# Bias rows on ScalarE's queue, weights on SyncE's in order of need, the norm row spread by a product, and twelve dummy products ahead of the first projection

## The chip, the cores and the metric

The kernel runs on all eight cores of one Trainium2 chip. Each core computes half of the query rows of one of four sequences. The time is the device time in microseconds of the slowest core; the cores don't exchange anything.

## The reference

One transformer layer on x of 4 x 512 x 256: attention with 16 query heads and 4 key and value heads of 128, then a feed-forward net with ternary weights.

```python
q = (x @ w_q + b_q).reshape(b, t, 16, 128)
kv = (x @ w_down + b_down) @ w_up + b_up            # latent of 64
k, v = the halves of kv, 4 heads each
q, k = apply_rotary(rmsnorm(q, qn_w)), apply_rotary(rmsnorm(k, kn_w))
s = q[head 0, :64] . k[head 0, :64], causal          # selection
sel = (top 64 keys of each row by s) | diagonal, causal
scores = tanh(q . k / sqrt(128) / 30) * 30 + alibi + (0 where sel, else -inf)
y = softmax(scores) @ v
y = y * sigmoid(y @ gate_w + gate_b)
h = layernorm(x + y @ w_o + b_o)
out = layernorm(h + gelu(h @ ternary(w1).T + b1) @ ternary(w2).T + b2)
```

ternary(w) rounds w / mean(abs(w)) to -1, 0 or 1.

## The kernel before

The program is written engine by engine. Each engine has a list of small steps in a fixed order, and semaphores join them; the order of the lists was written out by hand (or by a planner) and nothing is rescheduled at run time. Each core holds 256 query rows and 512 keys.

**Units.** Queries and keys are projected in 13 units (UNITS): unit 0 is query head 0 (q0), unit 1 the keys of head 0, units 2 and 3 the queries of heads 1 to 3, and then for each other key head one key unit and two query units. Each unit goes through project (TensorE), measure (ScalarE, sums of squares), mean_square and root (GpSimd), copy_unit (ScalarE), rotated_cos, rotated_sin and rotated_sum (VectorE or GpSimd), unit_scaled, turn (TensorE, transposes) and store_unit (ScalarE). A f32 product runs as two passes, and the trace lists each pass. Products recorded through the helper mm all carry line 503.

**The start.** SyncE's queue loads x for the keys with w_down (two parts), the trigonometric tables, and w_up. ScalarE's queue loads the bias columns (L847), the norm weights, broadcast to all 128 partitions (L848), and x for the queries with the query weights of head 0 (L849). VectorE splits the biases in a high and a low part (bias_parts, L925 and L928). SyncE waits for that split (L473), then issues four transfers that put the bias columns as rows: the query biases into brow_q, which lies in the tile h_hi_lo (L477), and the key and value biases into wB (L478). Behind these it issues the rest of the query weights, the constants, the gate weights, w_o and the residual rows. TensorE's list begins with keep_busy(6), which is six products of ones with ones whose result is never read, then latent (x @ w_down), keep_busy(6) again, and project(0). In project(0) the first bias product waits for brow_in. project(1) needs the latent as stored by ScalarE (store_latent) and VectorE (latent_low), the split of w_up (up_high, up_low) and the bias rows in wB. VectorE builds the rope tables (table_rows, L945) from the trigonometric tables and the norm weights, of which signs has turned half the columns.

**Selection.** Once units 0 and 1 are turned and stored, selection_scores gives the scores of head 0, store_selection (L981, L984) moves them to SBUF, and 16 rounds per tile of 128 rows find the top 64 (taken, L994 and L996). VectorE works on this alone for some 20 us, while TensorE projects the other units and computes scores of the first heads. The mask then goes into the distances (L1020), and biased(0) (L1029) starts the softmax of head 0. From there on the heads follow each other: scores, values, turn_y, gate, output, and then the feed-forward net (first, second).

## Time and profile before

| what | value |
| --- | --- |
| median of three runs | 133.39 us (132.95 to 133.76) |
| profiled execution, time | 132.6 us |
| its span on the slowest core (core 4) | 130.4 us |
| spans of the eight cores | 126.8 to 130.4 us |
| TensorE busy | 117.8 us (90%) |
| VectorE busy | 90.8 us (70%) |
| ScalarE busy | 76.3 us (59%) |
| GpSimd busy | 62.3 us (48%) |
| moved by DMA | 10.81 MB |

The span runs from a core's first to its last instruction; the time of the execution holds 2.2 us beside it. The profile page shows the slowest core in 40 slices of 3.26 us each. In its lines TensorE's granted clock, written in tenths of the full 2.4 GHz, is below full in slices 3 to 7, and full from slice 8 on but for the last. "Granted clock" of a stretch is the mean over it. The engines are PE (TensorE), PEld (its weight loads), DVE (VectorE), ACT (ScalarE), POOL (GpSimd) and SP (SyncE); a q behind a name is the engine's sequencer.

### The profile page before, as it was taken

The numbers are of one execution on the slowest core, as the hardware profiler recorded it, in microseconds if no ns is written. First come the engines' busy times: TensorE is split into PE (matmuls) and PEld (weight loads), VectorE is DVE, ScalarE is ACT, GpSimd is POOL, SyncE is SP. The second block draws the span as 40 slices with busy tenths as digits, with TensorE's granted clock in tenths as the row PEclk, the third lists the DMA queues.
The fourth block names the chain that finished last, engine by engine and source line by source line (L and its number), as shares of the span: only waits on it lengthen the run. The fifth ranks groups of instructions, "written<-read, shape, count | busy, mean of one in ns | idle before, by whom it ended". The sixth has DMA issues, their size and how long they took to land.

```text
span 130.4 us, 2295 instructions; the slowest of 8 cores (126.8 to 130.4 us)
## 1 busy us (share of the span) xinstructions
PE 117.8 (90%) x711; PEld 98.8 (76%) x711; DVE 90.8 (70%) x235; ACT 76.3 (59%) x226; POOL 62.3 (48%) x73
## 2 busy tenths in 40 slices
PE   6668599999999888999999999999999999989940
PEld 6236566746759465999988989999999898869930
DVE  5104855099999999999577758692895963469951
ACT  3110633859799649788698758855445642526401
POOL 8300085799999887785399543017114400030020
PEclk9977756999999999999999999999999999999995
DMA  4999999995000000790000000000000000000002
GB/s 90 183 250 291 351 247 324 304 314 204 5 0 3 0 0 0 266 380 3 0 3 3 5 0 0 0 5 0 0 0 0 0 5 0 0 0 0 0 5 80
DMA packets 3899, 10.81 MB, mean 83 GB/s; under 512 B 1328, under 2 KB 1840, under 8 KB 3376
## 3 DMA queue, kind: packets, MB, share of 16 engines
q1 hardware_dynamic: 3456, 9.99, 24.4%
q10 hardware_dynamic: 432, 0.68, 2.6%
q8 instruction: 6, 0.10, 0.3%
q14 instruction: 5, 0.04, 0.1%
HBM read 10.38 MB, written 0.26 MB: 82 GB/s over the span
## 4 chain that ended last, share of the span: by engine, by line
PE 56%; DVE 19%; issue 10%; DMA 9%; SPq 1%; ACT 1%; POOL 1%; POOLq 1%; DVEq 0%
PE psum L503 49%; DVE sel_work L996 7%; DVE top L994 6%; DMA h_hi_lo<-biases_hi_lo 6%; PE psum L584 3%; PE psum L669 3%; DMA bias_columns<-in_small 3%; DVE softcapped L1029 1%; SPq L478 1%; POOL ln_rstd L1219 1%; DVE bn_stats L1101 1%; DVE rotation_terms L436 1%; DVE sel_work L981 1%; POOLq L128 1%; DVE distance L1020 1%
## 5 line engine op out<-in xcount | busy, mean ns | idle before, releaser
L503 PE MATMUL psum<-V_and_twos,probs 128*128 128x129 f32 x192 | 24.2, 276 | 0.0
L503 PEld LDWEIGHTS psum<-V_and_twos,probs 128*128 128x128 f32 x192 | 23.0, 192 | 0.7 <-ACT probs L818 0.4
L448 POOL TENSOR_TENSOR rotated<-rotation_terms 128x512 f32<-128x512 f32 (+2 forms) x12 | 14.6, 1217 | 10.8 <-issue 7.6
L503 PE MATMUL psum<-x_queries_T_and_w_q 128*128 128x512 f32 (+2 forms) x40 | 18.3, 587 | 0.7 <-DMA x_queries_T_and_w_q<-in_x_wq 0.6
L503 PE MATMUL psum<-w_o,y_gated 128*128 128x256 f32 x64 | 16.5, 382 | 0.0
L763 ACT ACTIVATE squares<-psum 128x128 bf16<-128x128 f32 x48 | 12.7, 298 | 6.2 <-PE psum L503 6.2
L1029 DVE SCALAR_TENSOR_TENSOR softcapped<-distance,softcapped 128x640 f32<-128x640 f32 x16 | 13.9, 882 | 1.5 <-ACT softcapped L809 1.5
L1200 POOL TENSOR_TENSOR rstd<-mean_squares,minus_half 128x4 f32<-128x4 f32 (+2 forms) x13 | 14.5, 1114 | 0.7
L1214 POOL TENSOR_SCALAR rope_tables<-x_queries_T_and_w_q,w_half_scale 128x512 f32<-128x512 f32 x4 | 7.0, 1740 | 16.1 <-DVE w_half_scale L1048 11.8
L503 PEld LDWEIGHTS psum<-x_queries_T_and_w_q 128*128 128x128 f32 x40 | 8.0, 224 | 7.0 <-issue 4.6
L503 PE MATMUL psum<-qT_hi_lo,kT_hi_lo 128*128 128x512 f32 (+3 forms) x72 | 12.9, 328 | 0.0
L818 ACT ACTIVATE probs<-softcapped 128x640 f32<-128x640 f32 x16 | 11.6, 736 | 2.0 <-DVE softcapped L1029 1.7
L503 PEld LDWEIGHTS psum<-w_o,y_gated 128*128 128x128 f32 x64 | 11.3, 190 | 1.4 <-DVE y_gated L1092 0.3
L503 PEld LDWEIGHTS psum<-qT_hi_lo,kT_hi_lo 128*128 128x128 f32 x72 | 11.3, 188 | 1.2 <-issue 0.2
L1219 POOL TENSOR_TENSOR ln_rstd<-ln_var,minus_half 128x2 f32<-128x2 f32 x2 | 1.9, 925 | 20.9 <-DVE ln_var L1109 20.9
L503 PEld LDWEIGHTS psum<-ones_square 128*128 128x128 f32 x56 | 9.2, 248 | 2.2 <-DVE ones_square L917 1.0
L763 ACT ACTIVATION_READ_ACCUMULATOR squares<-psum 128x1 f32 x48 | 10.8, 230 | 0.0
L1194 POOL TENSOR_SCALAR mean_squares<-sum_squares 128x4 f32<-128x4 f32 (+2 forms) x13 | 3.1, 239 | 15.1 <-ACT squares L763 14.3
L503 PE MATMUL psum<-ones_square 128*128 128x128 f32 x56 | 9.3, 334 | 1.0 <-DVE ones_square L917 1.0
L503 PE MATMUL psum<-y_T,gate_w 128*128 128x256 f32 x32 | 9.8, 387 | 0.0
L996 DVE MATCH_REPLACE8 sel_work<-top,sel_work 128x256 f32<-128x256 f32 (+1 forms) x16 | 8.6, 542 | 0.0
L994 DVE MAX8 top<-sel_work 128x8 f32<-128x256 f32 (+1 forms) x16 | 8.4, 552 | 0.2
(114 smaller groups left out, 248.6 us busy)
## 6 DMA issues: line engine op xcount, KB each, us to landing
w_o<-in_w_o SPq DMA_DIRECT2D x1, 2048.0 KB, 18.3
x_queries_T_and_w_q<-in_w SPq DMA_DIRECT2D x2, 1024.0 KB, 7.7
x_queries_T_and_w_q<-in_x_wq SPq DMA_DIRECT2D x3, 512.0 KB, 8.6
gate_w<-in_gate_w SPq DMA_DIRECT2D x1, 1024.0 KB, 11.9
x_keys_T_and_w_down<-in_x_down SPq DMA_DIRECT2D x2, 320.0 KB, 4.8
w_up_twice<-in_w_up SPq DMA_DIRECT2D x1, 512.0 KB, 11.5
softcapped<-in_trig SPq DMA_DIRECT2D x1, 384.0 KB, 9.7
x_queries_T_and_w_q<-in_x_wq ACTq DMA_DIRECT2D x1, 384.0 KB, 10.5
```

What stands on the lines that cost most here:

```text
L448: ops.tensor_tensor(s, rot[:, i % 2, 0, 0:HD * n], rot[:, i % 2, 1, 0:HD * n], ALU.add).then_inc(added[i], 1)
L503: return pe.matmul(o, lhsT, rhs, start=start, stop=stop, skip_group_check=True)
L584: m = pe.transpose(o, qn[:, i % 2, HD * n:HD * (n + 1)], ident)
L669: m = pe.transpose(yT_ps[:, P * j:P * (j + 1)], yq[:, s % 2, j, :], ident)
L763: m = nc.scalar.activation(sq[:, i % 2, HD * n:HD * (n + 1)], unit_psum(i)[:, HD * n:HD * (n + 1)], ACT.Square, accum_out=ssq[:, i, n:n + 1])
L818: nc.scalar.activation(live(pr[:, s % 2, :]), halves(capped_head(s)), ACT.Exp, scale=SOFTCAP).then_inc(probs_done, 1)
L994: nc.vector.max(top8[:, j, :], v).then_inc(topk_link[j], 1)
L996: nc.vector.match_replace(v, top8[:, j, :], v, TAKEN).then_inc(topk_link[j], 1)
L1029: nc.vector.scalar_tensor_tensor(v, D[:].rearrange("p (k c) -> p k c", c=STEP), -slope(s) / SOFTCAP, v, ALU.mult, ALU.add).then_inc(biased ...
L1200: nc.gpsimd.tensor_tensor(rstd[:, i, 0:n], msq[:, i, 0:n], mhalf[:, 0:n], ALU.pow).then_inc(rstd_done, 1)
L1214: nc.gpsimd.tensor_scalar(below[:, 0, :], wraw[:, i, o], wscale[:, 2 + i:3 + i], None, ALU.is_lt).then_inc(compared, 1)
L1219: nc.gpsimd.tensor_tensor(lnr[:, n, :], lnv[:, n, :], mhalf[:, 0:NQT], ALU.pow).then_inc(lnr_done, 1)
```

## The change

The change has these parts:

- The norm weights come as one row of 2 KB into partition 0 of w_o's tile. VectorE turns the signs there, and TensorE spreads the row over all partitions by a product with a row of ones (spread_norms) into PSUM bank 6, from where table_rows reads it.
- All weights go on SyncE's queue: x_down, the first head of w_up (64 KB), the query weights of head 0 with x, the trigonometric tables, the next query weights, the constants, the rest of w_up, and so on. w_o waits for spread_norms, since the row lies in its tile.
- The bias rows are issued on ScalarE's queue, in the order key and value, query, layer. ScalarE does a Copy of one column first.
- TensorE runs keep_busy(12) in place of keep_busy(6) ahead of project(0).
- The semaphores of the cosine and sine terms are joined to one, and halve_gate_bias comes later.
- The lists of all five engines are in a new order.

The diff, cut to its core (the order lists are shown up to the softmax of the first heads):

```diff
-        nw = work[:, 0:4 * HD]
+        nrow = wo[0:1, :, :].rearrange("p h d -> p (h d)")[:, 0:4 * HD]
...
+        nw = ps[:, 6, :]
...
-            eng.wait_ge(cos_done[i], 1)
-            eng.wait_ge(sin_done[i], 2)
+            eng.wait_ge(terms_done[i], 3)
...
-            sp.dma_start(trig_in.rearrange("p c n h -> p (c n h)"), trig).then_inc(trig_loaded, 16)
-            sp.dma_start(wup[:], w_up).then_inc(wup_in, 16)
-
-            sp.wait_ge(bias_split, 1)
-            sp.wait_ge(setup_pool, 3)
-            sp.wait_ge(setup_dve, 2)
-            for part in range(2):
-                sp.dma_start(brow_q[part:part + 1, :].bitcast(F32), bhl[:, part, 0:NQ // P].bitcast(F32)).then_inc(brow_in, 16)
-                sp.dma_start(wB[LATENT + part:LATENT + part + 1, :].bitcast(F32), bhl[:, part, BC:].bitcast(F32)).then_inc(bup_in, 16)
-            for i in range(1, 5):
-                at = slice(KD * TQ + WQ_AT[i], KD * TQ + WQ_AT[i + 1])
+            sp.dma_start(wup[:, 0:HD], w_up[:, 0:HD]).then_inc(wup_in[0], 16)
+            for i in range(5):
+                at = slice(KD * TQ + WQ_AT[i] if i else 0, KD * TQ + WQ_AT[i + 1])
                 sp.dma_start(xwq[:, at], x_wq[:, at]).then_inc(wq_in[i], 16)
+                if i == 0:
+                    sp.dma_start(trig_in.rearrange("p c n h -> p (c n h)"), trig).then_inc(trig_loaded, 16)
                 if i == 1:
                     sp.dma_start(con[:, 0:C_OFFDIAG], table[:, 0:C_OFFDIAG]).then_inc(con_in, 16)
-            for part in range(2):
-                sp.dma_start(brow[part:part + 1, :].bitcast(F32), bhl[:, part, NQ // P:BC].bitcast(F32)).then_inc(layer_bias_in, 16)
+                    sp.dma_start(wup[:, HD:], w_up[:, HD:]).then_inc(wup_in[1], 16)
             sp.dma_start(con[:, C_OFFDIAG:C_END], table[:, C_OFFDIAG:C_END]).then_inc(offdiag_in, 16)
             sp.dma_start(D[:], dist).then_inc(D_in, 16)
             sp.dma_start(gw[:], gate_w).then_inc(gw_in, 16)
+            sp.wait_ge(nw_spread, 1)
             sp.dma_start(wo[:], w_o).then_inc(wo_in, 16)
...
+            def spread_norms():
+
+                pe.wait_ge(nw_signed, 2)
+                mm(nw, ones[0:1, :], nrow, True, True).then_inc(nw_spread, 1)
...
+                if i == 1:
+                    pe.wait_ge(key_tables, 4)
+                    pe.wait_ge(row_tables, 4)
...
-            keep_busy(6); latent(); keep_busy(6); project(0); project(1); project(2); project(3); keep_busy(4); turn(0)
-            project(4); turn(1); values_of(0); selection_scores(0); selection_scores(1); project(5); project(6)
-            values_of(1); scores(0); project(7); turn(2); turn(3); values_of(2); project(8); project(9); scores(1)
...
+            keep_busy(6); latent(0); latent(1); spread_norms(); keep_busy(12); project(0); project(1); project(2)
+            project(3); keep_busy(4); turn(0); project(4); turn(1); values_of(0); selection_scores(0); selection_scores(1)
+            project(5); project(6); scores(0); values_of(1); turn(2); project(7); turn(3); project(8); values_of(2)
...
             act.dma_start(cols[:], small).then_inc(cols_in, 16)
-            act.dma_start(nw, norm_w.partition_broadcast(P)).then_inc(nw_loaded, 16)
-            act.dma_start(xwq[:, 0:KD * TQ + WQ_AT[1]], x_wq[:, 0:KD * TQ + WQ_AT[1]]).then_inc(wq_in[0], 16)
+            act.dma_start(nrow, norm_w.unsqueeze(0)).then_inc(norm_row_in, 16)
+            act.wait_ge(setup_dve, 1)
+            nc.scalar.activation(warm[:], ones[:, 0:1], ACT.Copy)
+            act.wait_ge(bias_split, 1)
+            act.wait_ge(setup_pool, 3)
+            act.wait_ge(setup_dve, 2)
+            for part in range(2):
+                act.dma_start(wB[LATENT + part:LATENT + part + 1, :].bitcast(F32), bhl[:, part, BC:].bitcast(F32)).then_inc(bup_in, 16)
+            for part in range(2):
+                act.dma_start(brow_q[part:part + 1, :].bitcast(F32), bhl[:, part, 0:NQ // P].bitcast(F32)).then_inc(brow_in, 16)
+            for part in range(2):
+                act.dma_start(brow[part:part + 1, :].bitcast(F32), bhl[:, part, NQ // P:BC].bitcast(F32)).then_inc(layer_bias_in, 16)
...
-            halve_gate_bias(); store_latent(0); up_high(); store_latent(1); measure(0); measure(1); measure(2); measure(3)
...
+            store_latent(0); store_latent(1); measure(0); measure(1); up_high(); measure(2); measure(3); store_unit(0)
+            copy_unit(2); store_unit(1); measure(4); copy_unit(3); store_values(0); copy_unit(4); measure(5); measure(6)
...
-                dve.wait_ge(nw_signed, 2)
+                dve.wait_ge(nw_spread, 1)
                 dve.wait_ge(trig_loaded, 16)
...
-            bias_parts(0); bias_parts(1); signs(1); signs(3); table_rows(KEY_COS, 0); table_rows(ROW_COS, 0)
-            table_rows(ROW_COS, 1); table_rows(ROW_SIN, 0); table_rows(ROW_SIN, 1); latent_low(); up_high()
-            table_rows(KEY_COS, 1); table_rows(KEY_SIN, 0); up_low(); up_low_rest(); table_rows(KEY_SIN, 1)
...
-            not_selected(1); rotated_sin(dve, nc.vector, 7, 0); not_selected(0); own_kept(0); own_kept(1); distances(0)
...
+            signs(1); bias_parts(0); bias_parts(1); signs(3); latent_low(); table_rows(ROW_COS, 0); up_high(); up_low()
+            table_rows(KEY_COS, 0); table_rows(ROW_COS, 1); table_rows(ROW_SIN, 0); table_rows(KEY_COS, 1)
+            table_rows(KEY_SIN, 0); table_rows(KEY_SIN, 1); table_rows(ROW_SIN, 1); rotated_sin(dve, nc.vector, 0, 0)
+            rotated_sin(dve, nc.vector, 0, 1); rotated_cos(dve, nc.vector, 0); rotated_sin(dve, nc.vector, 1, 0)
+            rotated_sin(dve, nc.vector, 1, 1); rotated_cos(dve, nc.vector, 1); up_low_rest(); rotated_sum(dve, nc.vector, 1)
...
-            mean_square(0); root(0); rotated_sum(pool, nc.gpsimd, 0); unit_scaled(pool, nc.gpsimd, 0); mean_square(1)
...
+            mean_square(0); rotated_sum(pool, nc.gpsimd, 0); root(0); mean_square(1); unit_scaled(pool, nc.gpsimd, 0)
...
```

## Rows read from the trace of the kernel before

**Rows 1.** Spans and mean granted clock of three of the eight cores.

```profile
core 0: 126.8 us, clock 0.995
core 4: 130.4 us, clock 0.949
core 5: 128.1 us, clock 0.994
```

**Rows 2.** Chain that ended last, core 4: start us, us, what.

```profile
0.73 3.42 DMA bias_columns<-in_small
...
4.63 0.51 SPq L477
...
5.18 1.22 SPq L478
...
6.44 7.88 DMA h_hi_lo<-biases_hi_lo
```

**Rows 3.** Timeline, first bias product on cores 0, 5, 4: start, us [idle before].

```profile
13.25 0.33 PE L503 MATMUL psum<-h_hi_lo,ones_r 128*128 128x128 f32 x1 [0.50 <-DMA h_hi_lo<-biases_hi_lo]
...
14.49 0.33 PE L503 MATMUL psum<-h_hi_lo,ones_r 128*128 128x128 f32 x1 [0.46 <-DMA h_hi_lo<-biases_hi_lo]
...
14.36 0.33 PE L503 MATMUL psum<-h_hi_lo,ones_r 128*128 128x128 f32 x1 [1.40 <-DMA h_hi_lo<-biases_hi_lo]
```

**Rows 4.** Timeline, VectorE's first selection operation on cores 0 and 4.

```profile
22.55 0.42 DVE L981 TENSOR_TENSOR sel_work<-psum,constants 128x256 f32<-128x256 f32 x1 [2.90 <-PE psum L503]
...
26.27 0.42 DVE L981 TENSOR_TENSOR sel_work<-psum,constants 128x256 f32<-128x256 f32 x1 [4.80 <-PE psum L503]
```

**Rows 5.** Stretches, core 4: busy us (count) by engine, PEclk, DMA share, GB/s.

```profile
5.00:7.00 2.00, 0.35 (x1) 0.00 (x0) 0.00 (x0) 0.00 (x0) 0.00 (x0) 1.00 0.84 120
15.00:21.00 6.00, 6.00 (x19) 4.48 (x18) 4.34 (x11) 2.58 (x19) 3.41 (x6) 0.50 1.01 274
```

**Rows 6.** Timeline, TensorE on cores 0 (two), 4 (two) and 1.

```profile
7.26 2.07 PE L503 MATMUL psum<-x_keys_T_and_w_down 128*128 128x512 f32 x2 [0.71 <-DMA x_keys_T_and_w_down<-in_x_down]
...
9.13 2.77 PE L503 MATMUL psum<-ones_square 128*128 128x128 f32 x12
...
7.57 1.80 PE L503 MATMUL psum<-x_keys_T_and_w_down 128*128 128x512 f32 x2 [2.22 <-DMA x_keys_T_and_w_down<-in_x_down]
...
22.28 1.05 PE L503 MATMUL psum<-ones_square 128*128 128x128 f32 x8
...
9.72 2.08 PE L503 MATMUL psum<-x_keys_T_and_w_down 128*128 128x512 f32 x2 [3.77 <-DMA x_keys_T_and_w_down<-in_x_down]
```

**Rows 7.** Stretches, core 0, columns as in rows 5.

```profile
22.50:42.00 19.50, 18.93 (x84) 12.12 (x82) 19.00 (x55) 15.76 (x78) 18.66 (x25) 1.00 0.35 120
42.00:50.00 8.00, 6.97 (x46) 5.34 (x47) 7.78 (x18) 5.56 (x17) 6.66 (x8) 1.00 0.25 84
50.00:109.50 59.50, 59.48 (x411) 54.79 (x411) 42.17 (x98) 40.28 (x86) 24.73 (x21) 1.00 0.06 25
```

**Rows 8.** DMA issues, core 4: KB each, median us from issue to landing.

```profile
sel_work<-in_norm_w ACTq DMA_DIRECT2D x1, 256.0 KB, 7.0
...
h_hi_lo<-biases_hi_lo SPq DMA_DIRECT2D x2, 8.0 KB, 8.1
...
bias_columns<-in_small ACTq DMA_DIRECT2D x1, 26.5 KB, 3.4
```

**Rows 9.** The page's slices of 3.26 us, core 4: what the DMA engines moved.

```profile
GB/s 90 183 250 291 351 247 324 304 314 204 5 0 3 0 0 0 266 380 3 0 3 3 5 0 0 0 5 0 0 0 0 0 5 0 0 0 0 0 5 80
```

**Rows 10.** Stretches, cores 4 and 1, columns as in rows 5.

```profile
11.00:12.00 1.00, 0.69 (x5) 0.50 (x3) 0.57 (x3) 0.00 (x0) 0.00 (x0) 0.85 1.11 278
...
15.00:16.00 1.00, 1.00 (x10) 1.00 (x8) 1.00 (x3) 0.66 (x2) 0.00 (x0) 0.74 1.01 333
```

**Rows 11.** Timeline, core 0: GpSimd's third root, VectorE's rest of w_up.

```profile
19.20 1.16 POOL L1200 TENSOR_TENSOR rstd<-mean_squares,minus_half 128x3 f32<-128x3 f32 x1
...
13.69 1.07 DVE L967 TENSOR_TENSOR w_up_lo_bias<-w_up_twice,w_up_hi_hi 64x896 fp32r<-64x896 f32 x1
```

More of the change, by code:

```diff
@@ L261, in layer_program @@
         xk_in = [sem(f"xk_in{k}") for k in range(KD)]
-        wup_in = sem("wup_in")
+        wup_in = [sem(f"wup_in{i}") for i in range(2)]
         cols_in = sem("cols_in")
@@ L267, in layer_program @@
         trig_loaded = sem("trig_loaded")
[L268 removed]
+        norm_row_in = sem("norm_row_in")
+        nw_spread = sem("nw_spread")
         nw_signed = sem("nw_signed")
@@ L290, in layer_program @@
         rstd_done = sem("rstd_done")
-        cos_done = [sem(f"cos_done{i}") for i in range(NU)]
-        sin_done = [sem(f"sin_done{i}") for i in range(NU)]
+        terms_done = [sem(f"terms_done{i}") for i in range(NU)]
         added = [sem(f"added{i}") for i in range(NU)]
@@ L509, in keep_busy, with latent @@
                     mm(ps[:, bank, 0:P], ones[:], ones[:], True, True)
-            def latent():
-                for k in range(KD):
-                    pe.wait_ge(xk_in[k], 16)
-                    m = mm(v_ps, wdn[:, k, :], xkT[:, k, :], k == 0, k == KD - 1)
-                m.then_inc(lat_mm, 1)
+            def spread_norms():
+                pe.wait_ge(nw_signed, 2)
+                mm(nw, ones[0:1, :], nrow, True, True).then_inc(nw_spread, 1)
+            def latent(k):
+                pe.wait_ge(xk_in[k], 16)
+                m = mm(v_ps, wdn[:, k, :], xkT[:, k, :], k == 0, k == KD - 1)
+                if k == KD - 1:
+                    m.then_inc(lat_mm, 1)
             def project(i):
@@ L746, in _ @@
-            values(11); output(7); turn_y(10); values(12); gate(9); pair_scores(14); turn_y(11); gate(10); values(13)
-            output(8); output(9); gate(11); turn_y(12); output(10); turn_y(13); gate(12); values(14); output(11); gate(13)
-            turn_y(14); values(15); gate(14); output(12); turn_y(15); output(13); gate(15); output(14); second_bias(0)
-            output(15); keep_busy(12, 6); turn_x1(0); turn_x1(1); second_bias(1); first(0, 0); first(2, 0); first(3, 0)
-            first(0, 1); first(1, 0); first(1, 1); first(2, 1); first(3, 1); first(4, 0); first(4, 1); first(5, 0)
@@ new lines, in _ @@
+            scores(1); project(9); turn(4); values_of(3); project(10); project(11); scores(2); turn_mask(0); turn_mask(1)
+            project(12); turn(5); values(0); scores(3); turn(6); turn_y(0); values(1); pair_scores(4); gate(0); turn(7)
+            values(2); turn_y(1); values(3); gate(1); pair_scores(6); turn(8); turn_y(2); output(0); gate(2); turn(9)
+            values(4); turn_y(3); output(1); gate(3); values(5); turn_y(4); pair_scores(8); gate(4); turn(10); output(2)
+            turn_y(5); output(3); gate(5); values(6); values(7); turn_y(6); pair_scores(10); output(4); turn(11); gate(6)
@@ new lines, in _ @@
+            values(8); output(5); turn(12); turn_y(7); values(9); pair_scores(12); gate(7); values(10); turn_y(8)
+            pair_scores(14); gate(8); values(11); output(6); turn_y(9); output(7); output(8); gate(9); turn_y(10)
+            values(12); gate(10); turn_y(11); output(9); values(13); gate(11); output(10); turn_y(12); values(14); gate(12)
+            turn_y(13); values(15); gate(13); turn_y(14); output(11); output(12); gate(14); turn_y(15); output(13); gate(15)
+            output(14); output(15); keep_busy(12, 6); turn_x1(0); turn_x1(1); second_bias(0); second_bias(1); first(0, 0)
@@ L754, in _ @@
+            first(1, 0); first(2, 0); first(0, 1); first(3, 0); first(1, 1); first(2, 1); first(3, 1); first(4, 0)
+            first(4, 1); first(5, 0); second(0); first(7, 0); first(6, 0); first(5, 1); second(1); first(6, 1); first(7, 1)
+            second(2); second(3); second(4); second(5); second(6); second(7)
         @block.scalar
@@ new lines, in _ @@
+            rotated_cos(pool, nc.gpsimd, 3); mean_square(5); rotated_sin(pool, nc.gpsimd, 4, 0); root(5)
+            rotated_sum(pool, nc.gpsimd, 3); rotated_cos(pool, nc.gpsimd, 4); rotated_sin(pool, nc.gpsimd, 4, 1)
+            rotated_sum(pool, nc.gpsimd, 4); rotated_sin(pool, nc.gpsimd, 5, 0); rotated_sin(pool, nc.gpsimd, 6, 0)
+            rotated_sin(pool, nc.gpsimd, 6, 1); rotated_cos(pool, nc.gpsimd, 5); rotated_cos(pool, nc.gpsimd, 6)
+            rotated_sin(pool, nc.gpsimd, 5, 1); rotated_sum(pool, nc.gpsimd, 6); mean_square(6); mean_square(7); root(6)
@@ new lines, in _ @@
+            rotated_sum(pool, nc.gpsimd, 5); root(7); mean_square(8); root(8); mean_square(9); root(9); mean_square(10)
+            rotated_sum(pool, nc.gpsimd, 7); root(10); unit_scaled(pool, nc.gpsimd, 7); mean_square(11)
+            rotated_sum(pool, nc.gpsimd, 8); unit_scaled(pool, nc.gpsimd, 8); rotated_sum(pool, nc.gpsimd, 9)
+            unit_scaled(pool, nc.gpsimd, 9); mean_square(12); rotated_sum(pool, nc.gpsimd, 10)
+            unit_scaled(pool, nc.gpsimd, 10); root(11); rotated_sum(pool, nc.gpsimd, 11); rotated_sum(pool, nc.gpsimd, 12)
@@ L1240 @@
+            root(12); unit_scaled(pool, nc.gpsimd, 11); ternary_below(0); ternary_below(2); ternary_below(4)
+            ternary_below(6); deviation(0); deviation(1)
 def kernel(**inputs):
```

137 lines of the change are left out of this document (54 added, 83 removed).

## Prediction

> **What bounds the kernel now.** I read the spans of all cores first, then the chain that ended last, then the start of each core on the timeline. The eight cores run the same program on their own query rows, and the time is that of the slowest. Spans lie between 126.8 and 130.4 us [rows 1], so something costs some cores 3.6 us and others nothing. On core 4, the slowest, the chain begins with the load of the bias columns, two small splits on VectorE, four bias transfers issued on SyncE's queue, and a bias transfer that lands 7.88 us after its issue, at 14.31 [rows 2]. There TensorE, which has done the unbiased part of its first projection by then, gets its first bias product. Call the start of that product S. It is 13.25 on core 0, 14.49 on core 5 and 14.36 on core 4 [rows 3].
>
> Now subtract S from the span. Core 0: 126.8 - 13.25 = 113.55. Core 5: 128.1 - 14.49 = 113.6. Core 4: 130.4 - 14.36 = 116.0 [rows 1, 3]. So there are two kinds of core. What separates them is over by the time selection starts: from VectorE's first selection operation to the end it is 126.8 - 22.55 = 104.25 us on core 0 and 130.4 - 26.27 = 104.1 on core 4 [rows 1, 4]. The 2.4 us lie between S and selection (9.3 us against 11.9). In 15 to 21 us core 4 had a granted clock of 0.50, the lower of TensorE's two levels (1.2 GHz) [rows 5]. It had stood idle before it, among others 1.40 us waiting for the bias rows [rows 3]. What the level is worth shows in the passes of the dummy products: 0.13 us each at the upper one (eight in 1.05, core 4) and 0.23 early on (twelve in 2.77, core 0) [rows 6]. For core 0 the column says 1.00 at that time too, so early on I go by the durations.
>
> From selection on TensorE is the bound: on core 0 it is busy 18.93 of 19.50 us, 6.97 of 8.00 and 59.48 of 59.50 in the three stretches up to 109.5 [rows 7]. No reordering can win more than the 0.57 + 1.03 + 0.02 = 1.6 us of idleness there. So the change acts by S, by the clock level after S, and by little else.
>
> **The change part by part.** *Norm weights.* Before, 256 KB went out on ScalarE's queue as a broadcast, 7.0 us from issue to landing [rows 8]. In 5 to 7 us the DMA engines of core 4 were busy 0.84 of the time and moved 120 GB/s, against 274 in 15 to 21 us at a share of 1.01 [rows 5]: the early transfers hold the engines and bring little. The change loads one row of 2 KB. Also the 384 KB with the first query weights now wait in SyncE's queue behind x_down and 64 KB of w_up. So x_down (640 KB) has only 29 KB beside it. By the page's slices 90 and 183 GB/s [rows 9] move 293 KB by 3.26 us and the other 376 KB in 2.05 us more: its second half lands near 5.3 us. Bounds: 4.8 if the engines speed up at once, and 7.26 as on core 0 now [rows 6].
>
> *TensorE up to S.* Six dummies end near 4.0 as now; x_down's first half comes near 4.3. Then come two latent products (2.07 us each at the lower level [rows 6]), the product that spreads the norm row (not in the trace; same shape 128x512 in two passes, so 2.07 at the lower level, about 1.0 at the upper), twelve dummies = 24 passes (24 x 0.23 = 5.5 or 24 x 0.13 = 3.1 us), and the unbiased part of the first projection (1.1 or 0.6). Sum from 4.3: 12.8 us at the lower level, 6.8 at the upper. The clock rises in between: core 4, busy from 7.57, has a mean of 0.85 in 11 to 12 us, so 1.00 again from about 11.3, 3.7 us on; core 1, busy from 9.72, has 0.74 in 15 to 16, so from about 15.5, 5.8 us on [rows 6, 10]. I take these two from 4.3, since TensorE is now fed with hardly a gap: rise at 8.1 gives S = 8.1 + 9.0 x 0.53 = 12.9 (9.0 of the 12.8 are left then, and 6.8 / 12.8 = 0.53); rise at 10.1 gives 10.1 + 7.0 x 0.53 = 13.8. Over eight cores the last takes the late end: S = 14.0. The twelve dummies are thus no free filler: they alone decide that S is not 12.
>
> *Bias rows on ScalarE's queue.* VectorE now waits for the norm row first (one issue slot, 0.45 us, behind the bias columns), so the split ends at 5.1 rather than 4.6, where SyncE's first issue stands now [rows 2]. ScalarE then issues six transfers, each 0.51 to 1.22 us by SyncE's issues of the same transfers [rows 2], and the query bias is third and fourth. The fourth issue starts 3 x 0.51 to 3 x 0.87 later, at 6.6 to 7.7. Landing after issue: 3.4 us as for the bias columns, also small and on ScalarE's queue, or 8.1 as now behind w_up [rows 8]. That is 10.0 to 11.1, or 14.7 to 15.8. I take the near one, since the queue ahead of it now holds kilobytes. So the bias is there before S = 14.0, and the idle gap that goes before core 4's drop of the clock is gone. Here the Trainium skill speaks against the change: "DMA: Bandwidth & Descriptors", section "Issuing engines are not separate DMA queues", says that the queues of both issuers run on the same 16 engines and interleave, so a move saves only issue time. The 256 KB at 7.0 us beside SyncE's traffic agree with that; if the rule is the whole story, the 8.1 us stays, and that is the second rival below.
>
> What is queued behind these issues on ScalarE: the latent's two stores. ScalarE is free at 5.1 + 3.1 to 5.1 + 5.2 = 8.2 to 10.3, the latent is ready near 8.4, so the stores slip up to 1.9 us and end by 11.7. The second projection needs them and comes after S: no cost.
>
> *Order of the weights.* SyncE no longer waits for the split. The trig table (384 KB more) and the rest of w_up come at the 250 to 290 GB/s of the slices that follow by about 9 and 12.5 us; the rope tables (eight short operations) start near 11 and should be done before the first rotation needs them at S + 1.9. The w_o load waits for the spread product near 9 us, with the residual rows behind it; both are needed only by the output product, long after the mask. The halved gate bias, the early Copy that pulls ScalarE's table load forward, and one semaphore in place of two for the rotation terms: nothing on the path.
>
> *From S to selection.* At the upper level this is 9.3 us now. It hangs on GpSimd: its third root ends at 20.36 [rows 11], and only then can ScalarE scale and copy a unit and after it store the keys. The change puts the first rotated sum ahead of the first root, which makes GpSimd wait for VectorE: about 0.4 us later. The rest of w_up's low part (1.07 us on VectorE [rows 11]) now stands before the key sum; GpSimd's chain covers about that. I charge +0.4. Bounds 0 and 1.1.
>
> *After selection.* All orders are new, the operations the same. One 0.42 us rotation leaves VectorE's path ahead of the mask; I credit 0.3. Bounds: 1.6 gained, as above; 2 lost, four stalls of the 0.5 us kind that it now has.
>
> **Sum.** 14.0 + 113.6 + 0.4 - 0.3 = 127.7 us of span for the slowest core, against 130.4. Around the span lie 132.6 - 130.4 = 2.2 us, so 129.9 against 132.6. The runs' median, 133.39, is 0.8 above that profiled execution and their fastest 0.35; as part of that scatter should be the clock level, which no longer varies, I add 0.5: **130.4 us**, 2.2% faster.
>
> **Rivals.** (1) *The new order also takes up TensorE's idle time and S is early*: S = 13.0 and 1.3 off: 130.4 - 1.0 - 1.3 = 128.1 us. For it: idleness sits around the mask, 1.03 of 8 us [rows 7]. Against: nothing was idle in the 59.5 us after. (2) *The bias rows still come late* (8.1 us from issue): S near 14.5 with an idle gap and the lower level after it, as on core 4: 14.5 + 116.0 + 0.1 + 2.2 = 132.8 us, and up to 0.5 more for the scatter: no change; the fall of only some cores' clock would do. (3) *The dummies set S and make it slower*: if x_down lands at 7.6 as now, the 10.7 us that follow at the lower level end at 18.3, and with a rise 5.8 us on at 7.6 + 5.8 + 4.9 x 0.53 = 16.0. Times: 16.0 + 113.6 + 0.1 + 2.2 + 0.5 = 132.4, and 134.7 at the lower level throughout. The price is the second six dummies, 1.6 to 2.8 us; it turns slower once S passes 17.0 on any core. Against it: the 256 KB that held x_down up are gone. (4) *The new order stalls TensorE* after 50 us, where each stall counts in full: +2, 132.4 us.
>
> **Chances.** Forecast 0.50 (129.4 to 131.4), rival 1 0.15, rival 2 0.15, rival 3 0.12, rival 4 0.08. The 0.5% that a measurement can tell lies at 132.7 and 134.1. Faster: 0.50 + 0.15, most of rival 4 (0.05), 0.06 of rival 2, 0.02 of rival 3 = 0.78. Same: 0.02 + 0.06 + 0.03 = 0.11. Slower: 0.01 + 0.03 + 0.07 = 0.11. Range: from rival 1, 128.1, to the middle of rival 2, 133.0; what lies beyond is most of rival 3 and an order better than I bound.
>
> **What would show it.** Right: x_down's second product before 6.5 us; no idle time of TensorE before its first bias product; S between 12.9 and 14.1 on all cores; granted clock 1.00 from S on everywhere and spans within about 1 us; span minus S near 113.7. Wrong: a wait for h_hi_lo (rival 2), dummies still at 0.23 us after 11 us (rival 3), or span minus S away from 113.6 at the upper level, which is the new order at work (rivals 1 and 4).

## The result, and the profile after

The change makes the kernel slower: 138.22 us (median of four runs, 138.02 to 138.87) against 133.57 for the kernel before on the same chip, a ratio of 1.042 (95% interval 1.036 to 1.047). The profiled execution took 138.02 us, with a span of 135.9 on its slowest core, 6. The spans of all cores, with the mean granted clock (before: [rows 1]):

```profile
core 0: 135.5 us, clock 0.959
core 4: 134.0 us, clock 0.983
core 6: 135.9 us, clock 0.956
```

The eight spans, 134.0 to 135.9 us, lie within 1.9 us of each other (3.6 in before). Some executions of any kernel fall in a slower state of the chip: every ratio leaves them out, a time is the median of all runs, and the second and the ninth experiment below, with too few others for a ratio, stand with the single times of those others.

The chain that ended last, core 6 (start us, us, what), against [rows 2]:

```profile
0.73 4.17 DMA bias_columns<-in_small
...
5.92 0.68 ACTq L855
...
6.63 0.66 ACTq L857
...
7.32 12.43 DMA h_hi_lo<-biases_hi_lo
...
19.79 5.83 PE psum L497 x19
```

It is the chain of before with a longer middle link. The issue of the last query bias row starts at 6.63 us, at the early end of the forecast's 6.6 to 7.7; the transfer, from 7.32, lands 12.4 us later. TensorE on core 6, then on core 4 (timeline: start us, us, passes, idle before):

```profile
4.76 1.98 PE L497 MATMUL psum<-x_keys_T_and_w_down 128*128 128x512 f32 x4 [0.79 <-DMA x_keys_T_and_w_down<-in_x_down]
6.67 1.12 PE L497 MATMUL psum<-w_o,ones_square 1*128 1x512 f32 x2
7.72 2.94 PE L497 MATMUL psum<-ones_square 128*128 128x128 f32 x24
10.51 0.61 PE L497 MATMUL psum<-x_queries_T_and_w_q 128*128 128x128 f32 x4
19.79 0.48 PE L497 MATMUL psum<-h_hi_lo,ones_r 128*128 128x128 f32 x1 [8.68 <-DMA h_hi_lo<-biases_hi_lo]
...
10.17 4.41 PE L497 MATMUL psum<-ones_square 128*128 128x128 f32 x24
...
18.67 0.33 PE L497 MATMUL psum<-h_hi_lo,ones_r 128*128 128x128 f32 x1 [3.64 <-DMA h_hi_lo<-biases_hi_lo]
```

x_down's two products now run back to back from 4.76 (in before the second half came at 7.26 to 9.72 [rows 6]). The spread product, the twelve dummies and the unbiased part of the first projection are over at 11.1, and then TensorE waits 8.68 us for the bias row. Behind this gap the granted clock falls, on core 4, whose gap is 3.64 us, only from 20 us on and for less time (0.52 in 20 to 22 us, 0.62 in 22 to 24). Stretches of core 6, columns as in [rows 5]:

```profile
12.00:14.00 2.00, 0.00 (x0) 0.00 (x0) 2.00 (x8) 0.00 (x0) 0.00 (x0) 1.00 0.98 285
...
16.00:18.00 2.00, 0.00 (x0) 0.00 (x0) 0.00 (x0) 0.00 (x0) 0.00 (x0) 0.50 1.06 301
...
24.00:26.00 2.00, 2.00 (x6) 1.16 (x5) 1.75 (x4) 1.41 (x6) 1.83 (x4) 0.74 0.98 344
```

The DMA engines are full all the while (a mean of 289 GB/s from 7.3 to 19.8 us, at a share of 1.01): the bytes that pass are SyncE's weights. The page's queues (packets, MB, share) and issues (KB each, median us to landing) of core 6, against [rows 8]:

```profile
q1 hardware_dynamic: 2880, 10.36, 25.6%
q10 hardware_dynamic: 1010, 0.06, 0.5%
...
w_up_lo_bias<-biases_hi_lo ACTq DMA_DIRECT2D x2, 4.0 KB, 9.8
h_hi_lo<-biases_hi_lo ACTq DMA_DIRECT2D x2, 8.0 KB, 11.5
```

On all eight cores the median for h_hi_lo is 10.1 to 11.5 us. ScalarE's queue moves 0.06 MB in 1010 packets; while its fourth bias transfer is under way, SyncE's moves some 3.5 MB (12.4 us at 289 GB/s). (q10 is ScalarE's: with the six transfers on SyncE's queue, in the second experiment, it has 146 packets.)

Where the 5.5 us of span come from, slowest core to slowest core: S is 19.79 against 14.36 (+5.4); from S to the first selection operation 11.11 against 11.91 (-0.8; both with the lower clock level in it); from there to the end 105.0 against 104.1 (+0.9).

### The profile page after: what moved, and what is told of

It is laid out like the page before. It is cut to its first block, busy times and chain, and to the rows that moved or that the text cites. A ratio compares the mean times of both kernels' runs of the same rounds, so it can differ in the third digit from the quotient of the medians.

```text
span 135.9 us, 2322 instructions; the slowest of 8 cores (134.0 to 135.9 us)
## 1 busy us (share of the span) xinstructions
PE 117.5 (86%) x725; PEld 99.0 (73%) x725; DVE 91.9 (68%) x235; ACT 76.2 (56%) x227; POOL 63.5 (47%) x73
## 3 DMA queue, kind: packets, MB, share of 16 engines
q1 hardware_dynamic: 2880, 10.36, 25.6%
q10 hardware_dynamic: 1010, 0.06, 0.5%
## 4 chain that ended last, share of the span: by engine, by line
PE 51%; POOL 14%; issue 14%; DMA 12%; DVE 2%; ACT 2%; ACTq 1%; POOLq 1%; DVEq 0%
PE psum L497 46%; DMA h_hi_lo<-biases_hi_lo 9%; POOL rotated L448 4%; POOL rotation_terms L437 4%; DMA bias_columns<-in_small 3%; POOL rotation_terms L424 3%; POOL rstd L1207 3%; PE psum L670 3%; PE psum L585 2%; POOL mean_squares L1201 1%; ACTq L855 1%; DVE softcapped L1038 1%; DVE bn_stats L1109 1%; ACT squares L764 1%; ACT probs L818 1%
## 5 line engine op out<-in xcount | busy, mean ns | idle before, releaser
L764 ACT ACTIVATE squares<-psum 128x128 bf16<-128x128 f32 x48 | 12.8, 297 | 12.7 <-PE psum L497 12.7
L1220 POOL TENSOR_SCALAR rope_tables<-x_queries_T_and_w_q,w_half_scale 128x512 f32<-128x512 f32 x4 | 7.7, 1912 | 22.0 <-DVE w_half_scale L1057 18.7
L497 PE MATMUL psum<-x_queries_T_and_w_q 128*128 128x512 f32 (+2 forms) x40 | 17.4, 563 | 0.0
L497 PE MATMUL psum<-w_o,y_gated 128*128 128x256 f32 x64 | 16.3, 382 | 0.1
L818 ACT ACTIVATE probs<-softcapped 128x640 f32<-128x640 f32 x16 | 11.8, 739 | 5.3 <-DVE softcapped L1038 5.1
L1038 DVE SCALAR_TENSOR_TENSOR softcapped<-distance,softcapped 128x640 f32<-128x640 f32 x16 | 14.7, 922 | 0.0
L497 PE MATMUL psum<-h_hi_lo,ones_r 128*128 128x512 f32 (+2 forms) x10 | 7.0, 702 | 8.7 <-DMA h_hi_lo<-biases_hi_lo 8.7
L1207 POOL TENSOR_TENSOR rstd<-mean_squares,minus_half 128x4 f32<-128x4 f32 (+2 forms) x13 | 13.9, 1073 | 0.5
L1201 POOL TENSOR_SCALAR mean_squares<-sum_squares 128x4 f32<-128x4 f32 (+2 forms) x13 | 3.5, 272 | 19.1 <-ACT squares L764 18.2
L497 PEld LDWEIGHTS psum<-qT_hi_lo,kT_hi_lo 128*128 128x128 f32 x72 | 11.1, 188 | 1.6 <-issue 0.7
L497 PE MATMUL psum<-ones_square 128*128 128x128 f32 x68 | 9.8, 305 | 1.0 <-DVE ones_square L926 1.0
L497 PEld LDWEIGHTS psum<-h_hi_lo,ones_r 128*128 128x128 f32 x10 | 2.2, 222 | 10.7 <-DMA h_hi_lo<-biases_hi_lo 8.9
L1225 POOL TENSOR_TENSOR ln_rstd<-ln_var,minus_half 128x2 f32<-128x2 f32 x2 | 1.4, 712 | 16.9 <-DVE ln_var L1117 16.9
## 6 DMA issues: line engine op xcount, KB each, us to landing
gate_w<-in_gate_w SPq DMA_DIRECT2D x1, 1024.0 KB, 15.3
w_up_twice<-in_w_up SPq DMA_DIRECT2D x1, 448.0 KB, 10.9
```

The source lines that it names most:

```text
L497: return pe.matmul(o, lhsT, rhs, start=start, stop=stop, skip_group_check=True)
L764: m = nc.scalar.activation(sq[:, i % 2, HD * n:HD * (n + 1)], unit_psum(i)[:, HD * n:HD * (n + 1)], ACT.Square, accum_out=ssq[:, i, n:n + 1])
L818: nc.scalar.activation(live(pr[:, s % 2, :]), halves(capped_head(s)), ACT.Exp, scale=SOFTCAP).then_inc(probs_done, 1)
L1038: nc.vector.scalar_tensor_tensor(v, D[:].rearrange("p (k c) -> p k c", c=STEP), -slope(s) / SOFTCAP, v, ALU.mult, ALU.add).then_inc(biased ...
L1201: nc.gpsimd.tensor_scalar(msq[:, i, 0:n], ssq[:, i, 0:n], 1.0 / HD, RMS_EPS, ALU.mult, ALU.add).then_inc(msq_done, 1)
L1207: nc.gpsimd.tensor_tensor(rstd[:, i, 0:n], msq[:, i, 0:n], mhalf[:, 0:n], ALU.pow).then_inc(rstd_done, 1)
```

## The experiments

Theory A: the small transfers on ScalarE's queue share the 16 engines with SyncE's, and what SyncE has issued ahead decides. Theory B: what SyncE issues behind them counts too, since the two queues take turns. "S" is as in the prediction. The first four kernels share one set of runs of before (133.54 us).

**SyncE waits for the split.** Only the wait returns; the bias rows stay on ScalarE's queue.

```diff
             for i in range(5):
...
+                if i == 1:
+                    sp.wait_ge(bias_split, 1)
```

> The changed kernel with one thing put back: SyncE waits for the bias split before it issues the second part of the query weights and all that follows, as before the change. The bias rows stay on ScalarE's queue. S is the start of the first bias product (17.98 to 19.79 us over the cores of the changed kernel). Theory A, the rows wait for the bytes that SyncE has issued ahead of them, whichever queue they are on: only 1.47 MB are ahead, S falls to 11 to 13 us and the time to about 131 to 132. Theory B, each small packet on ScalarE's queue takes turns with a large one of SyncE's, so that what is issued after them counts too: the large ones still come from 5.1 us on, S stays at 17 to 19 and the time above 136.

136.44 us, ratio 1.024 (1.012 to 1.035): neither theory's S. It is 15.8 to 17.0; core 7:

```profile
16.97 0.48 PE L499 MATMUL psum<-h_hi_lo,ones_r 128*128 128x128 f32 x1 [6.32 <-DMA h_hi_lo<-biases_hi_lo]
```

The wait keeps some 1.5 MB from going ahead, and the median landing falls from 10.1 to 11.5 us to 7.8 to 9.3: about 2.3 us. The bytes ahead are one part, and, as the third experiment shows, the smaller one.

**The same place, on SyncE's queue.** The six transfers are issued by SyncE right behind that wait.

```diff
+                if i == 1:
+                    sp.wait_ge(bias_split, 1)
...
+                    for part in range(2):
+                        sp.dma_start(wB[LATENT + part:LATENT + part + 1, :].bitcast(F32), bhl[:, part, BC:].bitcast(F32)).then_inc(bup_in, 16)
...
-                act.dma_start(wB[LATENT + part:LATENT + part + 1, :].bitcast(F32), bhl[:, part, BC:].bitcast(F32)).then_inc(bup_in, 16)
...
```

> The changed kernel with the six bias transfers on SyncE's queue again, behind the wait for the split and ahead of the second part of the query weights. Theory A (bytes ahead): same place in line as with the wait alone, S 11 to 13 us. Theory B (taking turns): in SyncE's own line nothing takes turns with them, so here too S is 11 to 13, and well below that of the run with the wait alone. Theory C, what is slow is the transfer itself (4-byte rows into one partition): S stays near 18.

133.35 us. Landing takes 2.7 to 4.4 us by the cores' medians. The issues (KB each, median us to landing) of core 6, then TensorE on cores 4 and 0:

```profile
h_hi_lo<-biases_hi_lo SPq DMA_DIRECT2D x2, 8.0 KB, 3.7
```

```profile
10.96 4.43 PE L507 MATMUL psum<-ones_square 128*128 128x128 f32 x24
...
15.60 0.30 PE L507 MATMUL psum<-h_hi_lo,ones_r 128*128 128x128 f32 x1
...
7.68 2.94 PE L507 MATMUL psum<-ones_square 128*128 128x128 f32 x24
```

The bytes ahead are those of the kernel above, and the landing is 5 us shorter; theory C is out. But two things differ: the rows' queue, and the time of SyncE's next bulk. A queue issues one transfer after the other, so the second part of the query weights goes out only behind the six bias issues. Core 0 here, then in the kernel above:

```profile
8.75 0.59 SPq L483 DMA_DIRECT2D x_queries_T_and_w_q<-in_x_wq  x1
...
5.63 0.33 SPq L475 DMA_DIRECT2D x_queries_T_and_w_q<-in_x_wq  x1
```

In 9 to 11 us the DMA engines of this core move 38 GB/s here and 274 there. So this run does not tell the queue from the pause; the next one does. What it adds is on the last pair, the layer's bias rows: the bulk is issued right behind them in the same queue, and they land after 3.1 us (core 0), as fast as with SyncE paused (3.2 in the next experiment).

S is 10.5 to 12.5 on five cores. On the other three the dummies ran for the most part at the lower level (0.18 to 0.20 us a pass in place of 0.12) and set S at 14.9 to 15.6: with the bias rows on time, the twelve dummies are the next bound, and they bind just the slowest cores.

Two cores with S near 11 differ too. Stretches (columns as in [rows 5]) of core 5, two, and of core 3, one:

```profile
20.00:22.00 2.00, 1.15 (x3) 0.71 (x4) 0.42 (x1) 2.00 (x13) 2.00 (x4) 0.87 0.93 306
22.00:24.00 2.00, 2.00 (x3) 0.50 (x2) 1.21 (x6) 1.09 (x4) 1.83 (x4) 0.50 1.09 356
...
22.00:24.00 2.00, 2.00 (x6) 0.87 (x5) 1.93 (x8) 1.09 (x4) 1.83 (x4) 1.00 1.08 340
```

Both begin selection at 21.58. Both had paused just before (1.15 of 2 us busy, the last pause 0.98 us for the stored keys). On core 5 the clock then stays at 0.50 until 28 us, on core 3 it does not, and from selection to the end they need 107.1 and 104.9 us. So a pause ahead of selection can cost 2.2 us behind it.

**ScalarE's queue with nothing beside it.** SyncE holds back the second query weights and all behind them until the bias rows have landed.

```diff
+                if i == 1:
+                    sp.wait_ge(bup_in, 32)
+                    sp.wait_ge(brow_in, 32)
```

> The changed kernel, bias rows on ScalarE's queue, but SyncE issues the second part of the query weights and all that follows only once the query, key and value bias rows have landed. Theories A and B: nothing large is beside them, S is 11 to 12 us, set by the twelve dummies, and the time is 129 to 131 unless the later weights come too late. Theory C (the transfer itself is slow): S at 16 or later.

132.81 us, ratio 0.995 (0.991 to 0.999), not the 129 to 131 expected. On ScalarE's queue the rows now land in 2.4 to 4.3 us; core 5's issues:

```profile
h_hi_lo<-biases_hi_lo ACTq DMA_DIRECT2D x2, 8.0 KB, 2.4
```

So the queue itself is not slow; it is slow beside SyncE's bulk. Queue and bytes ahead are those of the first experiment, where the rows took 7.8 to 9.3 us; only what SyncE issues behind them is gone. These 5 us are theory B's claim, that what is issued behind counts. That the two queues take turns packet by packet is the likely way, and is not measured. Slowest again are the cores whose dummies ran at the lower level (S 14.9 to 15.1).

**Query bias first.** On ScalarE's queue, the two query transfers ahead of the two of wB.

> The changed kernel with the query bias rows issued first and the key and value rows after them, nothing else. Theory B: two transfers of 8 small packets per engine fewer ahead, S falls from about 19 to about 16 us; project(1) then waits for the key rows, so the time falls by less than 3 us. Theory A: the first transfers land near 14 to 16.5 us in the changed kernel, so S is 16 to 17. If the order doesn't count, S stays at 18 to 20.

136.87 us, ratio 1.027 (1.016 to 1.038). S is 15.3 to 16.4, on the mean of the cores 3.1 us earlier than in the change for two transfers fewer ahead: some 1.6 us for each. But now project(1) waits for its rows (18.3 to 19.9), as the rows of wB land after 10.4 to 11.2 us (the cores' medians). The order in line decides which rows come first and quickens none.

**The move alone.** The kernel before with its six bias transfers on ScalarE's queue, SyncE not waiting, all else of before. (The wait stood ahead of these transfers and goes with them; the two are not told apart here.)

> The kernel before with one part of the change alone: the six bias transfers are issued on ScalarE's queue, in the order and behind the waits of the change, and SyncE no longer waits for the split. S is 13.25 to 14.87 us over the cores of the kernel before. If moving the rows is what delays them (small packets on ScalarE's queue against bulk on SyncE's), S goes to 18 to 20 and the time to 136 to 139, the loss of the whole change. If the loss came from the rest of the change (order of the weights, norm row), S stays below 16 and the time below 134.5.

136.6 us, ratio 1.023 (1.015 to 1.031); before here 133.52. S is 16.3 to 19.1, behind idle gaps of 3.5 to 5.9 us. TensorE on core 3, then VectorE's first selection operation there:

```profile
8.10 2.08 PE L495 MATMUL psum<-x_keys_T_and_w_down 128*128 128x512 f32 x2 [0.87 <-DMA x_keys_T_and_w_down<-in_x_down]
19.14 0.48 PE L495 MATMUL psum<-h_hi_lo,ones_r 128*128 128x128 f32 x1 [5.04 <-DMA h_hi_lo<-biases_hi_lo]
```

```profile
31.00 0.42 DVE L982 TENSOR_TENSOR sel_work<-psum,constants 128x256 f32<-128x256 f32 x1 [4.41 <-PE psum L495]
```

One part of the change carries 3.1 of its 4.7 us. From selection to the end it needs 104.0 to 104.1 us on all cores (135.0 - 31.00 on core 3), as the orders are those of before. In the change it is 104.4 to 105.0: there the new orders gain nothing and cost 0.4 to 0.9 us.

**Six dummies.** The second kernel above with six.

> The changed kernel with the bias transfers on SyncE's queue behind the wait for the split (as in the run that did only that), and six dummy products in place of twelve ahead of the first projection. In that run S was 10.5 to 12.5 us on the cores whose dummies ran at 0.12 us a pass and 14.9 to 15.6 on those at 0.2. If the twelve set S on those cores, S falls there by 12 passes of 0.23, to about 12 to 13, and the time from 133.3 to 130 to 131. If six are too few to hold TensorE's clock, the gap from S to selection grows to 12 us and more on some cores and the time stays above 132.

133.24 us, ratio 0.997 (0.991 to 1.002), not the 130 to 131 hoped for; the text's other case holds. S falls to 9.8 to 11.7 on six cores and 13.7 to 13.8 on the two whose dummies ran at the lower level (2.93 us). S came 1.8 us earlier on the slowest cores and the time hardly moved: from S to selection it grew on others to 12.8.

**Orders of before.** The kernel above with before's lists of all engines from the first projection on (but for turn(1), which TensorE does ahead of project(4)).

> As the run with six dummies, but with the orders of the kernel before on all engines from the first projection on; of the change's orders only the start stays, up to the rope tables, and the rest of w_up's low part comes behind the scaled keys. If the new orders cost what the traces say (S to selection 10.4 us against 9.3 at the upper clock level, selection to the end 104.9 against 104.2), this is 1.5 us or more below the run with the new orders: 128.5 to 129.5. If the orders don't matter, the two are equal within 0.3 us.

132.31 us, ratio 0.995 (0.989 to 1.001). From selection to the end it takes 104.0 to 104.3 us on seven cores (106.7 on core 1, with the clock at 0.50 behind the first selection scores); with the new lists 104.4 to 107.0. So the stretch behind selection is shorter, as expected, but the 1.5 us and more did not come: from S to selection it takes 10.4 us even on the best cores, not 9.3. The medians on one chip differ by 0.9 us, the ratios by 0.002, and the intervals overlap: in the time, a cost of the new orders is not shown.

**Keys stored first.** The kernel above, one more edit in ScalarE's list.

```diff
-            store_unit(0); copy_unit(2); store_unit(1)
+            store_unit(0); store_unit(1); copy_unit(2)
```

> As the run with the orders of before, with one swap: ScalarE stores the turned keys (store_unit(1)) ahead of copy_unit(2), which waits for GpSimd's third root. If GpSimd's chain sets the start of selection, S to selection falls by 0.5 to 1.0 us and the time with it. If VectorE's chain to the scaled keys sets it, nothing changes.

131.54 us, ratio 0.983 (0.976 to 0.989): faster than the kernel before and the changed one. That the swap did it is not shown: on the best cores S to selection is 10.4 us (10.42 to 10.48) with it and was 10.4 (10.43 to 10.45) without. On its best core (3) selection starts at 21.55 although S is 11.11. ScalarE there, then TensorE on core 0:

```profile
15.46 0.95 ACT L877 ACTIVATE w_up_hi_hi<-w_up_twice 128x896 fp32r<-128x896 f32 x1 [1.40 <-DMA w_up_twice<-in_w_up]
```

```profile
14.58 2.92 PE L507 MATMUL psum<-x_queries_T_and_w_q 128*128 128x384 f32 x4 [2.27 <-DMA x_queries_T_and_w_q<-in_x_wq]
```

Once S is early, the bulk itself is late: the rest of w_up and the second query weights. Behind that wait of 2.27 us core 0 has lost the upper clock level (2.92 us for a projection that takes 1.56 at it); core 6 waits 2.08 us and keeps it, core 7 waits 1.38 and does not.

**Twelve dummies again**, in the kernel above.

> The kernel of e8_keys with twelve dummy products in place of six ahead of project(0). Theory (the dummies are a floor under S: 1.5 us more of them at the upper level, 2.8 at the lower): the bias rows land at 10.5 to 11.4 us and six dummies end at 9.7 to 11.2, so twelve end at 11.3 to 12.8 at the upper level and S is 0.5 to 1.5 us later on most cores, at most 2.8 later where the clock has dropped: 132 to 134 us. Rival (they hold the clock at the upper level, so that no core spends 11.4 to 13.7 us from S to selection): S 0.5 to 1.5 later but S to selection 10.4 on all cores, slowest span 127 to 128, 130 to 131 us.

133.07 and 134.72 us (before 133.43), inside or above the theory's 132 to 134. In the profile seven cores have S at 11.2 to 12.9; core 3 has it at 15.25, with the dummies at 4.60 us, and the longest span, 132.5. The rival is half right: from S to selection it is 10.1 to 11.6 us on all cores (10.4 to 13.7 with six), so the level holds longer. But on cores 3 and 6 it fell after all, around 24 and 21 us, and they need 106.1 and 106.2 us from selection to the end. The twelve cost their slow cores more than they gave.

**The norm row alone.** The kernel before with the norm weights as one row, spread by a product, and nothing else.

> The kernel before with one part of the change alone: the norm weights as one row of 2 KB, signed on one partition and spread by a product; all else as before (bias rows on SyncE's queue behind the split, six dummies, orders of before). Prediction's reading of this part: without the 256 KB broadcast x_down's second half lands earlier than the 7.3 to 9.7 of before, though the 384 KB of query weights still run beside it: 6 to 8 us; the split and SyncE's bias issues are as before, behind 1.47 MB, so the bias rows still set S at 12.5 to 14 us and the gain is 0 to 1.5 us: 132 to 133.5 us. If the broadcast was not what held x_down, its second half stays at 7.3 to 9.7 and the time at 133.5; if what the queue carries ahead counts in full (0.25 MB at 0.25 to 0.3 MB per us), S is 1 us earlier: 132.5.

131.33 us (before 133.43), ratio 0.982 (0.972 to 0.992), better than the 132 to 133.5 expected. TensorE on core 3 and the issues of that core:

```profile
6.70 1.13 PE L506 MATMUL psum<-x_keys_T_and_w_down 128*128 128x512 f32 x2 [0.90 <-DMA x_keys_T_and_w_down<-in_x_down]
7.76 1.12 PE L506 MATMUL psum<-w_o,ones_square 1*128 1x512 f32 x2
13.22 0.33 PE L506 MATMUL psum<-h_hi_lo,ones_r 128*128 128x128 f32 x1 [0.45 <-DMA h_hi_lo<-biases_hi_lo]
```

```profile
h_hi_lo<-biases_hi_lo SPq DMA_DIRECT2D x2, 8.0 KB, 6.4
```

x_down's second half comes by 6.7 us, the bias rows land 5.3 to 6.4 us after issue rather than 6.8 to 8.1, and S is 11.8 to 13.9. One part of the change, taken alone, gives 1.8%, as much as the best combination with the rest. The size is uncertain, as it rests on three runs: the next kernel, which has this part too, came to 0.8% on another chip.

**The norm row, keys stored first.**

> The kernel of e10_norm (before with the norm row spread by a product) and in ScalarE's list the store of the turned keys ahead of copy_unit(2). In e10_norm's trace the copy (0.88 us with its idle time of 0.77 for the third root ahead) stands between the keys' turn and their store, and TensorE waits 0.84 us for the stored keys before the selection scores. Theory: selection starts 0.8 us earlier and all of it is kept, since TensorE and VectorE are bound from there: 130.5 us against 131.3. Rival: the copies come later and the first units' rotations on GpSimd with them, so TensorE waits later for what the selection gained: 131.3, no change.

131.73 us, ratio 0.992 (0.987 to 0.998). The rival holds: selection starts some 0.7 us earlier after S (8.6 to 9.4 us against 9.2 to 9.8 on the cores at the upper level), and from selection to the end it is 105.3 to 105.7 in place of 104.0 to 104.7. What the store gained was lost again behind selection; that the delayed copies did it is the reading of that text and not tested.

**w_up before the query weights**, in the kernel of "keys stored first".

> The kernel of e8_keys with the rest of w_up (448 KB) issued on SyncE's queue ahead of the next query weights, not behind them and the constants. In e8_keys ScalarE gets w_up's rest at 15.5 to 17.9 us (12.7 in before, core 0), after waits of 1.4 to 4.3 us, and TensorE waits 0.4 to 0.8 us for its low part before the value projection that stands ahead of the selection scores; but it also waits 1.3 to 2.3 us on four cores for those query weights at 14.1 to 14.6. Theory A (w_up's rest bounds selection): selection 0.5 to 1 us earlier, 130.5 to 131 us. Theory B (the two loads share one rate, and 448 KB at 0.25 to 0.3 MB per us put the query weights 1.5 to 1.8 us later, with a longer idle gap of TensorE): selection 0.5 to 1.5 us later, 132 to 133 us.

133.04 us, ratio 1.003 (0.998 to 1.008): that text's own theory B, the shared rate. Core 5:

```profile
16.99 2.92 PE L507 MATMUL psum<-x_queries_T_and_w_q 128*128 128x384 f32 x4 [5.39 <-DMA x_queries_T_and_w_q<-in_x_wq]
```

```profile
14.00:16.00 2.00, 0.00 (x0) 0.00 (x0) 0.86 (x2) 0.73 (x1) 1.83 (x3) 0.63 0.84 240
16.00:18.00 2.00, 1.01 (x2) 0.71 (x3) 1.82 (x3) 0.22 (x1) 0.05 (x1) 0.50 0.99 294
```

w_up's rest was there at 13.6 to 17.8, the query weights up to 2.4 us later, and in the gap of 5.39 us the clock fell (the second view: stretches, columns as in [rows 5]).

## Why the prediction was wrong

*The step that failed* is the landing of the bias rows: "I take the near one, since the queue ahead of it now holds kilobytes". Of the two rows that bounded it, 3.4 us for the bias columns and 8.1 us for the same rows behind w_up [rows 8], the near one was taken; measured were 10.1 to 11.5 us (medians of the cores), outside both. The wait of TensorE for these rows, forecast at nothing, is 3.6 to 8.7 us. The bias columns' transfer is issued at 0.7 us, in the slice in which only 90 GB/s move [rows 2, 9], so its row says nothing of a small transfer beside bulk. And the kernel before has no row with small transfers on one queue while the other is never paused: there they stood on SyncE's own queue, in line ahead of the bulk that followed. The change took away both, the place in line and SyncE's wait that kept 1.5 MB back. Of the delay, 2.3 us go with the bytes that the wait kept back (first experiment) and some 5 us with what SyncE issues beside the rows (first against third). What ScalarE's own queue held ahead did count too, but by transfers (1.6 us each), not by kilobytes.

Rival 2 named the mechanism, with the upper bound for its price, and not even that in full: it set S at 14.5 where its 8.1 us give 14.7 to 15.8. Its sentence from the Trainium skill ("DMA: Bandwidth & Descriptors", section "Issuing engines are not separate DMA queues": the queues share the 16 engines, and a move saves only issue time) points the right way. The runs agree that the queues share the engines; that a move saves issue time and does nothing else they do not bear out: with the wait that went with it, it lost 3.1 us. The forecast's upper end, 133.0, was the middle of that rival with 8.1 us; a bound from before's queue was no bound for another queue, and this cost named no third end beyond it.

*Term by term* (core 6, 135.9 against the forecast span of 127.7). S: 14.0 forecast, 19.79 measured, +5.8. S to selection: 9.3 + 0.4 = 9.7 forecast, 11.1, +1.4. Selection to the end: 104.25 - 0.3 = 103.95 forecast, 105.0, +1.05. Together 8.2. Around the span 2.1 us (2.2 forecast). The 0.5 for the scatter was 0.2.

- *Norm weights and x_down*: right. The second product follows the first without a wait on seven of eight cores (from 5.57 on the other), against the forecast's "before 6.5 us". The norm row alone bears it out, and it brings 1.8% by itself, a gain that the sum spent on the six more dummies.
- *TensorE up to S*: the dummies' mechanism was right. They end at 10.6 to 12.4 on seven cores and at 14.6 on core 4, where the clock rose late. Hidden here by the bias rows, they set S at 14.9 to 15.6 on the slowest cores once these came early (forecast 14.0 in the case without a wait), which is rival 3's mechanism without its late x_down. The 14.0 was 0.9 to 1.6 us too low.
- *The gap and the clock*: the link was right, its input wrong. The idle gap that was to be gone grew to 3.6 to 8.7 us, and in 22 to 24 us seven cores were at 0.50. Span minus S is 115.3 to 117.1, not 113.7.
- *Order up to selection*: +0.4 taken, bounds 0 and 1.1; on core 4 it is 29.06 - 18.67 = 10.39 against 9.30 on core 0 of before, so +1.1, the upper bound (this core's clock was low in 20 to 24 us, but core 4 of the second experiment, at 1.00, has 10.36 too). GpSimd there:

```profile
21.15 0.72 POOL L448 TENSOR_TENSOR rotated<-rotation_terms 128x256 f32<-128x256 f32 x1 [0.57 <-DVE rotation_terms L424]
...
23.48 1.86 POOL L1207 TENSOR_TENSOR rstd<-mean_squares,minus_half 128x4 f32<-128x4 f32 x1
...
25.70 1.16 POOL L1207 TENSOR_TENSOR rstd<-mean_squares,minus_half 128x3 f32<-128x3 f32 x1
```

  The wait of 0.57 us for VectorE was foreseen. The second root takes 1.86 us, where it takes 1.02 in before, while VectorE writes the low part of w_up. The third root's end, counted from S, is 8.19 against 7.11 [rows 3, 11]. In the second experiment, with the same orders, core 2 has that root at 1.06 us and 9.63 from S to selection, core 4 has 1.86 and 10.36, both at a clock of 1.00: so the order itself costs 0.3, near the 0.4 taken, and the slow root 0.7 where it strikes. When it strikes follows the subtraction's start, by the traces, though no run tests it: in the change and the first, second, third and sixth experiments the root takes 1.86 to 1.90 us on the eleven cores where the subtraction started 0.05 to 0.56 us before it, and 1.00 to 1.08 where it started 0.10 us or more after it. It is not the only cause of a slow root: 1.46 us also occurs where the subtraction was over before (core 6 of the second experiment).
- *Order after selection*: the wrong sign. A gain of 0.3 was credited, 0.4 to 0.9 us were lost. TensorE on core 4, the 59.5 us that answer to the last of [rows 7]:

```profile
56.56:116.06 59.50, 58.84 (x405) 53.91 (x404) 44.20 (x99) 39.44 (x85) 24.48 (x19) 1.00 0.03 9
```

  It is idle for 0.66 us where it was for 0.02.
- *Order of the weights*: too optimistic. The rest of w_up, forecast for about 12.5 us, landed at about 15.4 on core 6 (issued by 4.5, 10.9 us to landing). That cost nothing only because S was late. With S at 11 us, the rest of w_up and the second query weights become what is waited for.

Open: by what rule the engines serve the two queues; why the first small transfers already take some 9 us beside the bulk, where each one further ahead adds only 1.6, and which cores' clock falls at a pause that others pass without. None of these was tried.

## What to carry to other kernels

A small transfer with many packets that gates the start should not have bulk issued beside it. Put it on the queue of the bulk, in line ahead of it, or hold the bulk until it has landed: both gave a landing of some 2.4 to 4.4 us here, where a second queue beside running bulk gave 10.1 to 11.5. A duration taken from a quiet moment, or from another queue, is no bound for it. Look first at broadcasts: one row in place of 256 KB gave by itself about as much here as the best combination with the rest. And when a wait at the start goes, compute what lands next at the full DMA rate, before reordering what follows.

## What was not expected of the hardware

- The 8 KB bias transfers on ScalarE's queue took 10.1 to 11.5 us (medians of the cores) beside SyncE's 289 GB/s, 2.4 to 4.3 with SyncE paused, and 2.7 to 4.4 on SyncE's own queue, with the next bulk issued only behind them.
- The same 24 dummy passes took 2.94 us on some cores of a run and 4.4 to 5.5 on others, though the column of the granted clock reads 1.00 for both (core 4 of the second experiment, 10 to 14 us):

```profile
10.00:12.00 2.00, 2.00 (x7) 1.04 (x6) 1.51 (x5) 0.48 (x1) 0.00 (x0) 1.00 0.22 10
12.00:14.00 2.00, 2.00 (x11) 2.00 (x11) 1.73 (x7) 0.00 (x0) 0.00 (x0) 1.00 0.90 218
```

  That early, durations tell the level and the column doesn't.
- A GpSimd power of 128x4 took 1.86 to 1.90 us in place of 1.02 where a VectorE subtraction of 64x896 was already running at its start, and not where the subtraction began 0.10 us or more after it.
